# A transformer kernel: landmark stage with unnormalised probabilities and score products in 32-row tiles

### What is the reference?

```python
h = (x - mu) * jax.lax.rsqrt(var + 1e-05) * ln_w + ln_b
q, k, v = jnp.split(h @ w_qkv, 3, axis=-1)          # then to 8 heads of 16
q = to_heads(q) * SCALE
q_l = q.reshape(b, HEADS, M, l, DIM_HEAD).mean(3)   # means of l = 4 tokens
k_l = k.reshape(b, HEADS, M, l, DIM_HEAD).mean(3)
attn1 = softmax(q @ k_l.T)      # 256 x 64 per head and image
attn2 = softmax(q_l @ k_l.T)    # 64 x 64
attn3 = softmax(q_l @ k.T)      # 64 x 256
z = transpose(attn2) / (max of row sums * max of column sums)
for _ in range(6):
    xz = attn2 @ z
    z = 0.25 * z @ (13 * I - xz @ (15 * I - xz @ (7 * I - xz)))
out = attn1 @ z @ (attn3 @ v) + res                 # res: 33-tap conv of v
out = x + (out @ w_out + b_out)
```

### Which lines change?

In `landmarks`: the landmark means are taken of the normalised input h (columns 256 to 320 of `hT`) and projected with it, instead of being taken of q and k; the spread query has two copies (even and odd head of a pair) and the scores contract over the 32 rows of a pair of heads, so that the four products of an image lie in four row tiles of TensorE; q is stored unscaled, by SyncE, and the scale moves into the mask; column sums come from products of two columns; the scaling of attn2, the residual base and the copy of k_l move to GpSimd; `vs`, `at` and two copies go; the order of the steps in a tick changes on every engine. `y` (later z) is kept in block form, 2 x 17 columns a pair, with a column of ones. In `attend`: the probabilities stay undivided, the ones column gives their sum beside the product, and the 256 x 128 outputs are divided; scores use row tiles of 32 and one set of four banks; the product has tokens on the partitions, so it is transposed before the output projection; v is added by GpSimd. `pinv_apply` copies y and z by halves. Both image loops are unrolled in full, and the loads of the expert weights (2048 KB, two of 512 KB, 16 KB) are issued at the start of the experts.

```diff
+def own_block(y_all, n, hh, LD1=LD + 1):
+
+    return y_all[:, n * LP * 2 * LD1:(n + 1) * LP * 2 * LD1].rearrange("p (j e d) -> p j e d", j=LP, e=2)[:, :, hh, 0:LD]
...
-        ql = [sb(f"ql{i}", [P, LM]) for i in range(2)]
-        kl = [sb(f"kl{i}", [P, LM]) for i in range(2)]
...
                 sp.dma_start(keep["hank"][:, h, :], bass.AP(tensor=a["w_res_pad"].tensor, offset=h * 512 + 255 - P - (P - 1),
                                                             ap=[[1, P], [1, 3 * P]])).then_inc(s["t_loaded"], 16)
+            for n in range(IMGS):
...
+            def sims(n):
+                pe.wait_ge(s["qlx_done"], n + 1)
+                pe.wait_ge(s["k_done"], n + 1)
+                at_least(pe, s["pair_done"], LP * n)
+                for j in range(LP):
+                    r = slice(32 * j, 32 * j + 32)
+                    m = pe.matmul(sim_ps[:, j, 0:LKEYS], qlx[n % 2][r, :, :].rearrange("p h m -> p (h m)"), kc[n % 2][r, :],
+                                  start=True, stop=True)
+                m.then_inc(s["sim_ready"], 1)
...
+            def column_sums(n):
+
+                pe.wait_ge(s["at_done"], n + 1)
+                pe.wait_ge(s["qlx_done"], min(n + 2, IMGS))
+                at_least(pe, s["col_done"], n)
+                for jj in range(2):
+                    for q in range(2):
+                        m = pe.matmul(qk_ps[64 * q:64 * q + 64, 384 + 2 * jj:386 + 2 * jj], attn2(n)[:, 2 * jj + q, :], halves[:, :], start=True, stop=True)
+                m.then_inc(s["col_ready"], 1)
+
+            def project_k(n):
+                pe.wait_ge(s["hmean_done"], n + 1)
+                at_least(pe, s["qlx_done"], n)
+                at_least(pe, s["col_done"], n - 2)
+                pe.matmul(qk_ps[:, 0:LKEYS], w[:, P:2 * P], hT[n % 2][:, :], start=True, stop=True)
+                pe.matmul(qk_ps[:, LKEYS:LKEYS + LM], w[:, 0:P], hT[n % 2][:, TOK:LKEYS], start=True, stop=True).then_inc(s["k_ready"], 1)
+
+            def project_q(n):
+                pe.matmul(ht_ps[:, TOK:2 * TOK], w[:, 0:P], hT[n % 2][:, 0:TOK], start=True, stop=True).then_inc(s["q_ready"], 1)
+
+            def values(n):
+                pe.wait_ge(s["p3T_done"], 2 * n + 2)
+                at_least(pe, s["y_done"], n)
...
+            def transpose_y(n):
+                pe.wait_ge(s["yT_done"], n + 1)
+                at_least(pe, s["v_done"], min(n + 3, IMGS))
+                pe.transpose(v_ps[:, 384:512], yT[:, :], ident[:, :]).then_inc(s["y_ready"], 1)
...
+            for n in TICKS:
+                if live(n - 1):
+                    sims(n - 1)
                 if live(n):
...
+                    transpose_h(n)
+                if live(n - 2):
+                    transpose_p3(n - 2, 0)
+                if live(n - 3):
+                    transpose_y(n - 3)
+                if live(n - 2):
+                    transpose_p3(n - 2, 1)
+                if live(n - 2):
+                    column_sums(n - 2)
                 if live(n):
...
+                    project_k(n)
+                    project_q(n)
+                if live(n - 2):
+                    values(n - 2)
                 if live(n):
...
+                    project_v(n)
...
+            def reciprocals(n):
+                dve.wait_ge(s["pair_done"], LP * n + LP)
+                at_least(dve, s["y_done"], n - 1)
+                at_least(dve, s["at_done"], n - 1)
+                dve.reciprocal(rs[n % 2][:, :], sums[n % 2][:, :]).then_inc(s["rs_ready"], 1)
...
+            def maxima(n):
+                dve.wait_ge(s["sim_ready"], n + 1)
+                at_least(dve, s["pair_done"], LP * (n - 1))
+                dve.tensor_reduce(nm[n % 2][:, 0, :], sim_ps[:, :, 0:TOK], X, ALU.max, negate=True).then_inc(s["nm_ready"], 1)
+                dve.tensor_reduce(nm[n % 2][:, 1, :], sim_ps[:, :, TOK:LKEYS], X, ALU.max, negate=True).then_inc(s["nm_ready"], 1)
+
+            def scale_y(n):
+                dve.wait_ge(s["y_ready"], n + 1)
+                for hh in range(2):
+                    r = slice(64 * hh, 64 * hh + 64)
+                    m = dve.tensor_tensor(own_block(y_all, n, hh)[r],
+                                          v_ps[r, 384:512].rearrange("p (j e d) -> p j e d", j=LP, e=2)[:, :, hh, :],
+                                          rs[n % 2][r, 0:LP].unsqueeze(2).to_broadcast([64, LP, LD]), ALU.mult)
+                m.then_inc(s["y_done"], 1)
+
+            def mean_h(n):
+                dve.wait_ge(s["hT_done"], n + 1)
+                at_least(dve, s["hmean_done"], n)
+                dve.tensor_reduce(hsum[:, :], hT[n % 2][:, 0:TOK].rearrange("p (m l) -> p m l", l=4), X, ALU.add).then_inc(s["hsum_ready"], 1)
+                dve.wait_ge(s["hsum_ready"], n + 1)
+                dve.tensor_scalar(hT[n % 2][:, TOK:LKEYS], hsum[:, :], 0.25, None, ALU.mult).then_inc(s["hmean_done"], 1)
+
+            def spread_ql(n):
+                dve.wait_ge(s["k_done"], n + 1)
+                at_least(dve, s["sim_ready"], n - 1)
+                dve.tensor_tensor(qlx[n % 2][:, :, :], qk_ps[:, LKEYS:LKEYS + LM].unsqueeze(1).to_broadcast([P, 2, LM]),
+                                  hmask[:, :].unsqueeze(2).to_broadcast([P, 2, LM]), ALU.mult).then_inc(s["qlx_done"], 1)
+
...
+            def copy_y(n):
+                dve.wait_ge(s["yT_ready"], n + 1)
+                if n + 2 < IMGS:
+                    dve.wait_ge(s["v_ready"], n + 3)
+                at_least(dve, s["y_ready"], n)
+                dve.tensor_copy(yT[:, :], v_ps[:, 256:384]).then_inc(s["yT_done"], 1)
...
+            for n in TICKS:
+                if live(n - 2):
+                    reciprocals(n - 2)
+                if live(n - 3):
+                    scale_y(n - 3)
+                if live(n - 1):
+                    maxima(n - 1)
                 if live(n):
...
+                    mean_h(n)
+                if live(n - 2):
+                    row_sums(n - 2)
+                if live(n) and live(n + 1):
+                    norm(n + 1)
                 if live(n):
...
+                    spread_ql(n)
+                if live(n - 2):
+                    column_max(n - 2)
+                if live(n - 2):
+                    copy_y(n - 2)
+                if live(n):
+                    copy_v(n)
 
...
+            def copy_k(n):
+                act.wait_ge(s["k_ready"], n + 1)
+                at_least(act, s["sim_ready"], n - 1)
+                at_least(act, s["kl_done"], n - 1)
+                act.activation(kc[n % 2][:, :], qk_ps[:, 0:LKEYS], ACT.Copy).then_inc(s["k_done"], 1)
...
+            def exp(n):
+                act.wait_ge(s["nm_ready"], 2 * n + 2)
+                at_least(act, s["p3T_ready"], 2 * (n - 1))
+                at_least(act, s["rsum_ready"], n - 1)
+                at_least(act, s["at_done"], n - 1)
+                b = n % 2
+                for j in range(LP):
+                    act.activation(p3[b][:, j, :], sim_ps[:, j, 0:TOK], ACT.Exp, bias=nm[b][:, 0, j:j + 1], accum_out=sums[b][:, j:j + 1])
+                    act.activation(p2[b][:, j, :], sim_ps[:, j, TOK:LKEYS], ACT.Exp, bias=nm[b][:, 1, j:j + 1],
...
+            for n in TICKS:
                 if live(n):
...
+                    copy_h(n)
+                if live(n - 2):
+                    copy_p3(n - 2, 0)
+                    copy_p3(n - 2, 1)
                 if live(n):
...
+                    copy_k(n)
+                    copy_q(n)
+                if live(n - 1):
+                    exp(n - 1)
...
+            def normalise(n):
+                pool.wait_ge(s["rs_ready"], n + 1)
+                pool.tensor_tensor(attn2(n), p2[n % 2][:, :, :], rs[n % 2][:, LP:].unsqueeze(2).to_broadcast([P, LP, LM]),
+                                   ALU.mult).then_inc(s["at_done"], 1)
+
+            def residual_base(n):
+                both = t[:, 2 * n * P:(2 * n + 2) * P].rearrange("p (c d) -> p c d", c=2)
+                pool.wait_ge(s["hn_ready"], n + 1)
+                pool.tensor_tensor(both, both, r1[:, 2 * n:2 * n + 2].unsqueeze(2).to_broadcast([P, 2, P]), ALU.mult).then_inc(s["scaled"], 1)
+                pool.wait_ge(s["scaled"], n + 1)
+                pool.tensor_tensor(both, both, b_out[:, :].unsqueeze(1).to_broadcast([P, 2, P]), ALU.add).then_inc(s["biased"], 1)
+                pool.wait_ge(s["biased"], n + 1)
+                pool.tensor_tensor(both, both, nmr[:, 2 * n:2 * n + 2].unsqueeze(2).to_broadcast([P, 2, P]), ALU.add).then_inc(s["base_done"], 1)
+
+            def keep_kl(n):
+                pool.wait_ge(s["k_done"], n + 1)
+                pool.tensor_copy(kl_all[:, n * LM:(n + 1) * LM], kc[n % 2][:, TOK:LKEYS]).then_inc(s["kl_done"], 1)
+
...
+            for n in TICKS:
+                if live(n - 2):
+                    normalise(n - 2)
                 if live(n):
...
+                    residual_base(n)
+                    keep_kl(n)
...
         def _(dve):
```

(168 more changed lines are left out.)

420 lines of the change are left out of this document (105 added, 315 removed).

### What did one profiled run look like?

The page is one execution under the profiler, slowest core; times in us unless marked ns, Lnnn a source line. Parts: engine busy times, 40 slices in busy tenths (PEclk is TensorE's granted clock), DMA queues, the critical chain, the costliest instruction groups (busy, mean ns, idle before and its releaser), DMA issues. The chain is left out here.

```text
span 1672.1 us, 43121 instructions
## 1 busy us (share of the span) xinstructions
PE 1301.4 (78%) x15550; PEld 1024.8 (61%) x15550; DVE 1074.0 (64%) x2685; ACT 845.0 (51%) x2146; POOL 695.3 (42%) x663
## 2 busy tenths in 40 slices
PE   5988889895788888889999977777506984869970
PEld 2665656664556556479999964444406873859860
DVE  2566766675799999257778769999422553725542
ACT  1455655563566666244654624444405762636640
POOL 2344443442111111035656654444051576674535
PEclk9899998998899999999999989999657986979995
DMA  3000000001000000072000030000012332535532
GB/s 46 20 26 24 25 25 20 26 20 40 25 19 16 16 17 18 1 224 71 4 4 4 4 92 23 22 22 22 20 39 62 103 104 75 146 106 150 137 98 69
DMA packets 144407, 82.96 MB, mean 50 GB/s; under 512 B 38976, under 2 KB 139008, under 8 KB 144256
## 3 DMA queue, kind: packets, MB, share of 16 engines
q1 hardware_dynamic: 118400, 51.42, 11.2%
q0 software_dynamic: 8192, 16.79, 3.5%
q10 hardware_dynamic: 17664, 12.59, 2.4%
HBM read 35.67 MB, written 40.89 MB: 46 GB/s over the span
## 5 line engine op out<-in xcount | busy, mean ns | idle before, releaser
L1088 POOL TENSOR_TENSOR pi_base<-pi_wy,pi_lin 128x320 f32<-128x320 f32 x192 | 159.3, 868 | 139.8 <-ACT pi_lin L1056 139.8
L524 POOL TENSOR_TENSOR wa_sc<-wa_sc,wa_mx 128x1024 f32<-128x1024 f32 x64 | 121.7, 1901 | 203.9 <-DVE wa_mx L339 203.9
L1692 DVE SCALAR_TENSOR_TENSOR moe_act<-moe_g,moe_ws,moe_sil 128x256 f32<-128x256 f32 x184 | 80.5, 479 | 162.3 <-ACT moe_sil L1544 154.4
L1746 POOL DMA_INDIRECT x_sorted<-moe_vn,moe_idx x128 | 124.6, 974 | 130.5 <-DVE moe_idx L1669 92.3
L1754 POOL DMA_INDIRECT moe_gb<-y_sorted,moe_idx x128 | 122.5, 957 | 105.0 <-DMA y_sorted<-moe_yo 48.6
L1489 PE MATMUL moe_y<-moe_ws,moe_act 128*128 128x128 f32 x736 | 101.7, 283 | 50.5 <-DVE moe_yo L1699 50.4
L1489 PEld LDWEIGHTS moe_y<-moe_ws,moe_act 128*128 128x128 f32 x736 | 99.1, 198 | 58.8 <-DVE moe_act L1692 54.1
L1070 DVE SCALAR_TENSOR_TENSOR pi_cub<-pi_ps,pi_wy 128x320 f32<-128x320 f32 x192 | 94.3, 491 | 63.0 <-ACT pi_lin L1056 44.2
L897 POOL TENSOR_TENSOR lm_qlx<-lm_ql,keep_hmask 128x512 f32<-128x512 f32 x32 | 33.3, 1042 | 236.5 <-DVE lm_ql L813 236.5
L1055 ACT ACTIVATE pi_w<-pi_ps 128x256 f32<-128x256 f32 x192 | 88.4, 460 | 82.9 <-PE pi_ps L996 82.9
L333 DVE TENSOR_TENSOR wa_sc<-wa_s,wa_bm 128x512 f32<-128x512 f32 x128 | 82.2, 684 | 53.8 <-PE wa_s L216 53.8
(11 more groups left out here) (221 smaller groups left out, 3297.9 us busy)
## 6 DMA issues: line engine op xcount, KB each, us to landing
x_sorted<-pi_zeros SPq DMA_DIRECT2D x8, 1472.0 KB
moe_xr<-x_sorted SPq DMA_DIRECT2D x92, 128.0 KB
y_sorted<-moe_yo SPq DMA_DIRECT2D x92, 128.0 KB, 1.8
wa_x_in<-in_x ACTq DMA_DIRECT2D x16, 256.0 KB, 2.8
wa_kx<-wa_kT SPq DMA_DIRECT2D x256, 16.0 KB
q_scratch<-lm_qs ACTq DMA_DIRECT2D x32, 128.0 KB, 1.7
at_qT<-q_scratch ACTq DMA_DIRECT2D x32, 128.0 KB
out<-keep_t SPq DMA_DIRECT2D x32, 128.0 KB
```

The costliest lines, as they stand in the source:

```text
L524: pool.tensor_tensor(sc[u][:, :, :], sc[u][:, :, :], mx[u][:, :].unsqueeze(2).to_broadcast([P, HEADS, E]), ALU.subtract).then_inc(s["sub_d ...
L1088: pool.tensor_tensor(base[i][:, :, :], wy[i][:, :, :], lin[i][:, :, :], ALU.subtract).then_inc(s[f"base_done{i}"], 1)
L1746: pool.indirect_dma_start(out=x_sorted[c][:, :], out_offset=bass.IndirectOffsetOnAxis(ap=idx[:, k, CT * c + T:CT * c + T + 1], axis=0), in ...
```

### How fast was the old version?

| what | before |
|---|---|
| median of 3 runs | 1675.52 us (1673.1 to 1676.16) |
| the profiled execution, its own time | 1673.86 us |
| its span in the profile | 1672.1 us |
| busy share of the span | TensorE 78%, VectorE 64%, ScalarE 51%, GpSimd 42% |
| mean granted TensorE clock | 0.912 of full speed |
| `landmarks`, score products, first to last | 420.1 to 667.2 us, 32 images |
| `attend`, subtraction of the maxima, first to last start | 991.5 to 1174.4 us, 32 images |
| `landmarks`: ScalarE's exponentials of one pair of heads to the next | 0.74 us (530.51, 531.25, 531.99, 532.72) |
| `landmarks`: 256-column copies PSUM to SBUF by ScalarE | 0.38 us each, 0.28 from one start to the next |
| VectorE copies of 64 columns, `pinv_apply`, in and out | 186 and 283 ns |
| idle of all engines before expert tiles, 1230 to 1250 us | TensorE, VectorE, ScalarE 0.00 us busy |

### What was expected?

The prediction took VectorE to bound both stages before, and afterwards a loop of waits to bound landmarks and TensorE to bound attend. Sum: 1675.5 + 54 - 26 + 8, about 1711 us, range 1672 to 1750.

### Did it help?

The edit cost 3.9% of the run time.

The changed kernel took 1742.28 us (median of 4 runs, 1733.07 to 1766.56), the kernel before 1674.31 us (4 runs, 1671.17 to 1676.16). The ratio is 1.039, with a 95% interval of 1.0342 to 1.0437: slower by about 3.9%. The profiled execution has a span of 1742.7 us, against 1672.1 us before; the mean granted TensorE clock went from 0.912 to 0.851.

A forecast was written before the change was run, and what follows sets the result against it.

The forecast's parts named there:

- The forecast loop: In landmarks: a loop of waits from one image's scores to the next replaces VectorE's work as the limit, 9.9 us.
- The terms of TensorE ahead of the scaling: In landmarks: scores 0.8 us, hidden-state transposes 0.4, first half of probability transposes 0.6, y transpose 0.35, before VectorE scales y.
- those of the projection and the two copies: In landmarks: the projection takes 0.85 us and two ScalarE copies 0.6, between the landmark means and the exponentials.
- The old tick: In landmarks before the change: one tick taken as 8.07 us, the base for the added time.
- the term: In landmarks: 32 x 1.8 us makes 58 us more, of which 54 are kept, as some handovers overlap.
- That the stage would run at full clock: In landmarks: 54 us charged for the loop of waits and nothing for TensorE's clock.
- the transpose and the scaling of y: In landmarks: both lie on the loop of waits, 0.35 us on TensorE and 0.45 us on VectorE, ahead of the maxima.
- the transposes in front of them: In landmarks on TensorE: hidden-state transposes 0.4 us and the first half of the probability transposes 0.6, ahead of y's transpose.
- Four row tiles side by side: In landmarks: an image's score products run side by side on TensorE in an estimated 0.8 us, from 2.42 us.
- to gain 26 us: In attend: TensorE binds at 5.1 us a tick, 0.8 less than before, 26 us in all.
- to lose 8 us: In pinv_apply: half copies add about 0.2 + 0.2 us an image, 8 us of them exposed at group borders.
- The weight loads: At the start of the experts: they fall where engines idle for over 20 us, so nothing is counted.

### Why was the prediction right in its direction and short in its size?

The main cause of the slowdown is an order of steps on ScalarE that the change made expensive. In `landmarks` ScalarE copies k and q of the next image before it runs the exponentials of this one. Before the change that copy needed only the hidden state. Now the projection of the image also carries its landmark means, which VectorE takes behind the maxima, so maxima, means, projection, copies, exponentials and scores follow each other with hardly any overlap, and the long gaps left TensorE at a granted clock of 0.70. A tick of the stage went from 7.97 to 11.04 us. With the exponentials put ahead of the two copies and nothing else changed, the tick was 8.07 us, the clock 0.93, and the kernel took 1650.29 us instead of 1742.28. The same move in the kernel before was not run; VectorE was busy there for 119.23 of 130 us, so an estimate from that row is that at most 8% of the stage, 20 us, could have come off. Nor was the other way out run, the means ahead of the maxima.

Point by point:

- **That `landmarks` gets slower although VectorE's work falls by a third or more** held: a loop of waits took its place. The forecast loop was 9.9 us at full clock. With five products a tick added on TensorE that nobody reads, which held the clock up, it was 9.58 us from scores to scores. The terms of TensorE ahead of the scaling were too large (2.15 us and handovers, against 1.77), those of the projection and the two copies too small (0.85 and 0.6, against 1.01 and 0.77). The old tick was put at 8.07 us, which no run shows: the first to the last of 32 score groups, 420.1 to 667.2 us, are 7.97 a tick, which makes the term 3 us too small.
- **That the stage would run at full clock** is the step that failed. The sum charged 54 us for the loop and nothing for the clock; the stage lost 95 us. In the changed kernel a tick at a mean clock of 0.71 took 11.60 us, and the same loop at full clock 9.58. The unread products alone, which added work and raised the stage's clock to over 0.9, gave back 26 us (1716.14 us).
- **That the transpose and the scaling of y lie on the loop** held in kind and not in size. I gave them 0.35 and 0.45 us and the transposes in front of them 1.0. Moving the scaling behind the means gave 17 us in place of the 52 that I then expected: at half clock TensorE's own row of transposes and column sums, which ends at the same projection, was nearly as late. With the unread products as well, the same move was worth 27 us (1716.14 to 1688.92). The larger part was one that the forecast loop held but did not single out: means, projection and copies ahead of the exponentials.
- **The scores.** Four row tiles side by side were estimated at 0.8 us and took 0.82 at full clock, where the four products one after another had covered 2.42: a factor of 2.95. The Trainium skill, in "TensorEngine Tiling (Array Packing)", section Theoretical Speedup, gives up to 4 for a contraction of at most 32; the trace agrees with that bound and stays below it. With each of them waiting for its own bank alone, as before the change, nothing was gained (1747.97 us): the last product by itself took 1.4 us at half clock, and the four together 1.45.
- **`attend`** was to gain 26 us, and the stretch from its first scores to the first expert product got 45.5 shorter. TensorE does bind there, as forecast, but in 4.49 us a tick and not 5.1: the new value product covered 1.95 us in place of 2.1, the scores 0.73 in place of 0.9, and neighbouring steps overlap. Nearly half of the gain was missing from the term.
- **`pinv_apply`** was to lose 8 us and lost 13.6. The borders between the groups of eight images went from 10.5 to 14.5 us; VectorE's copies of y and attn2 for the next group took 5.2 us (894.22 to 899.44) in place of 2.6, and the granted clock over the 20 us around one border was 0.74, against 0.91 before.
- **The weight loads** moved to the start of the experts cost nothing, as forecast: from the last `attend` score product to the first expert product it is 98.8 us against 98.4, and from there to the end 402.2 against 401.8.

The sum was 1711 us, the measured time 1742.28. The 41 us that `landmarks` lost beyond its term, less the 19.5 that `attend` gained beyond its own, plus 5.6 in `pinv_apply` and some 7 at the borders of the stages, are 34 us, the distance between the forecast +36 us and the +70.6 of the profiled spans. That the time still lies inside the stated 1672 to 1750 us is luck: with the 26 us forecast for `attend` in place of 45.5 it would have been about 1762.

How the loss of `landmarks` splits between loop and clock is shown only in part. The two feed each other: the shorter loop by itself raised the clock from 0.70 to 0.93. The difference between 7.97 and 9.58 us, 50 us in 31 ticks, is the loop at full clock; the rest, 45 us, is put down to the clock, of which the unread products gave back 26 in the medians.

### What carries over to other kernels?

When a change takes work off the busiest engine, draw the loop from one buffer's filling to its next filling, through every engine's program order, and add it up: an engine that executes in order makes a step wait for whatever stands ahead of it, needed or not. A copy for the next item belongs behind the work that frees this item's buffer; here that one move was worth 92 us. And look at the granted clock of the stage that is to get emptier, since TensorE's own steps on the loop grow with it: the four score products took 1.45 us at half clock against 0.82.

### What did the runs show of the hardware?

- Five f32 products of 128x128 a tick that nobody reads made a stage faster: the granted clock over its first 110 us went from 0.67 to 0.90, and the kernel from 1742.28 to 1716.14 us. The Trainium skill says in "TensorE: Matmul & The Clock Gate", Part 1, What's actually happening, that the clock is gated by how busy the array has lately been, between 1.2 and 2.4 GHz. The trace agrees: the clock rose with the added products, and in the changed kernel the same two transposes covered 0.69 us at one level and, one tick later, 0.44 at the other.
- TensorE fell back although no single wait was long: the longest, of the scores for the exponentials, was 2.3 us, and it was busy for 77 to 79 us of each 110 at a clock of 0.67 to 0.77. With the order on ScalarE changed alone the mean clock of the stage came back to 0.93.
- A product that contracts over 32 rows is not shorter for it: with 320 columns its shortest instruction took 427 ns, against 432 for 128 rows. Alone it took about 1.4 us at half clock, as long as four of them in four row tiles (1.45 us). The gain of row tiles came only from the work side by side: released one bank at a time, the four covered 2.80 us at half clock.
